# Carrying most of the next batch's setup inside the chunks of the batch before

### Which function is being tuned?

```python
t = re + 1j * im                      # cos / sin of 16 angles per token
acc = jnp.prod(t, axis=-1)
h = concatenate([stack([acc.real, acc.imag], -1) @ kernel + bias, txt], axis=1)
q, k, v = split(layernorm(h) @ Wqkv + bqkv)     # 16 heads
q_l, k_l = means of q, k over each landmark's 66 tokens
attn1 = softmax(q @ k_l.T); attn2 = softmax(q_l @ k_l.T); attn3 = softmax(q_l @ k.T)
h = h + (attn1 @ (pinv(attn2, 6 steps) @ (attn3 @ v))) @ Wout + bout
h = h + ffn(layernorm(h))             # experts, gelu
```

### What does the change do?

The first batch's setup stays as it is, apart from the order of a few steps. For each later batch the text rows are normalised in the landmark loop of the batch before; in its chunk 0 the text rows are transposed, the coefficients `cf` are made, the landmark sums are formed and the text's queries and keys projected; in chunk 1 the landmark projections and the text's values follow. These use PSUM banks 7 and 6 beside the chunk's own values and output projections, and ScalarE copies the transposed rows, the sums and the projections out of PSUM (VectorE did the first two before). The parts in `tc` are made in chunk 7, and the coefficient tiles are transposed and copied in the ninth chunk and behind it, in banks 0, 1 and 2. For batches 1 and 2 the masked tables and the query table are made behind the ninth chunk as well; for batch 3 they stay in the setup. `qlt` becomes a view into `qkv_x`, so the masked tables are made from SBUF and not from PSUM. The sine functions of the next batch stand ahead of the copy of `xt`. The points of batches 2 and 3 are loaded one batch earlier. The routing's small sums move from the start of batch 1 to the end of batch 0.

Tables, banks and loads:

```diff
-        qkv_x = sb("qkv_x", [P, 3 * D])
+        qkv_x = sb("qkv_x", [P, 4 * D])
+        qkl = qkv_x[:, 3 * D:4 * D].rearrange("p (n j) -> p n j", n=4)
+        qlt, klt = qkl[:, 0:2, :], qkl[:, 2:4, :]
         qk_xt = sb("qk_xt", [P, 4, P])
...
-            return isinstance(v, int) and v == 0
+        COEF_AHEAD = (0, 1, 2, 3, 4, 5, 6, 8, 7)
+
+        def coef_bank(b, i):
+
+            if first(b):
+                return COEF_BANKS[i % 4]
+            return i % 2 if i < 6 else 2
+
+        def coef_count(b, i):
+
+            return C9 * b + (i if first(b) else COEF_AHEAD.index(i)) + 1
+
+        def text_bank(b):
+
+            return 2 if first(b) else 7
+
...
+            mixed.insert(3, ("text rows",))
...
 
-            load_points(2)
+            load_points(3)
...
-            load_points(3)
```

ScalarE:

```diff
+            def text_turned(b):
+
+                act.wait_ge(S["txnt_ps"], b + 1)
+                act.activation(txn_t[:, :, :], ps[:, text_bank(b), 0:256].rearrange("p (k c) -> p k c", k=2),
+                               ACT.Copy).then_inc(S["txnt_sb"], 1)
+
+            def landmark_sums(b):
+
+                act.wait_ge(S["lm_ps"], b + 1)
+                act.activation(lm_c[:, :], ps[:, text_bank(b), 256:256 + LM], ACT.Copy).then_inc(S["lm_sb"], 1)
+
+            def text_values(b):
+
+                act.wait_ge(S["v_ps"], b + 1)
+                if first(b):
+                    act.activation(qkv_x[:, 512:768], ps[:, 4, 0:256], ACT.Copy).then_inc(S["qkx_sb"], 1)
+                else:
+                    act.activation(qkv_x[:, 512:1024], ps[:, 6, :], ACT.Copy).then_inc(S["qkx_sb"], 1)
+
+            def setup_sequence(b, last):
+                if first(b):
+                    for i in range(0, C9, 2):
+                        coefficient_rows(b, i)
+                    text_values(b)
                 for i, (g, bank) in enumerate(G_ORDER):
                     act.wait_ge(S["g_ps"], 2 * b + i + 1)
                     act.activation(g[:, :], ps[:, bank, :], ACT.Copy).then_inc(S["g_first"], 1)
                     if i == 0:
                         act.wait_ge(S["s2_sub"], b + 1)
                         act.activation(s2[:, :, :], s2[:, :, :], ACT.Exp).then_inc(S["s2_exp"], 1)
+                if not last:
+                    sines(b + 1)
                 act.wait_ge(S["xt_ps"], b + 1)
                 act.activation(xt, pinv_bank(0), ACT.Copy).then_inc(S["xt_sb"], 1)
...
+                ahead = b + 1 < NB and k == CH
+                text = b + 1 < NB and k == 0
                 group(b, k, 0, 0, w)
                 group(b, k, 0, 1, w)
+                if text:
+                    text_turned(b + 1)
                 if prev:
                     u_copy(b, k - 1, 1, 1 - par, 512)
+                if ahead:
+                    coefficient_rows(b + 1, 0)
                 group(b, k, 0, 2, w)
                 group(b, k, 0, 3, w)
                 if before:
                     out_copy(b, k - 2, par, 0, i)
+                if ahead:
+                    coefficient_rows(b + 1, 2)
                 group(b, k, 1, 0, w)
                 group(b, k, 1, 1, w)
+                if text:
+                    landmark_sums(b + 1)
+                if b + 1 < NB and k == 1:
+                    text_values(b + 1)
                 u_copy(b, k, 0, par, w)
+                if ahead:
+                    coefficient_rows(b + 1, 4)
                 group(b, k, 1, 2, w)
                 group(b, k, 1, 3, w)
                 if before:
                     out_copy(b, k - 2, par, 1, i)
+                if ahead:
+                    coefficient_rows(b + 1, 6)
 
...
+                u_copy(b, CH, 1, 0, P)
                 out_copy(b, CH - 1, 1, 0, CH // 2 - 1)
-                u_copy(b, CH, 1, 0, P)
+                if not last:
+                    coefficient_rows(b + 1, CH)
                 out_copy(b, CH - 1, 1, 1, CH // 2 - 1)
```

VectorE:

```diff
+                if first(b) or b == NB - 1:
+                    masked(b, ql_bd, qlt, "qlbd_ready")
+                    masked(b, kl_bd, klt, "klbd_ready")
+                split_g(b, 0)
...
+                text_residual()
...
-                    own[1, 1] = [coefficients]
-                    own[CH - 1, 1] = [landmark_coefficient_parts]
-                    own[CH, 1] = own.get((CH, 1), []) + [lambda: residual_coefficient_parts(True)]
+                    own[0, 3] = [lambda: coefficients(b + 1)]
+                    own[0, 2] = [lambda: text_bias(b + 1)]
+                    own[CH - 1, 0] = [landmark_coefficient_parts]
+                    own[CH - 1, 1] = [lambda: residual_coefficient_parts(True)]
 
...
+                elif not last:
+                    masked(b + 1, ql_bd, qlt, "qlbd_ready")
+                    masked(b + 1, kl_bd, klt, "klbd_ready")
+                if not last:
+                    coefficient_rows(b + 1, CH - 1)
+                if b == 0:
+                    partition_sums()
```

TensorE:

```diff
+            def coefficients_ahead(b, i):
+
+                if i == 0:
+                    pe.wait_ge(S["tc_ready"], b + 1)
+                elif i in (2, 4):
+                    pe.wait_ge(S["coef_act"], 5 * b + i // 2)
+                elif i in (3, 5):
+                    pe.wait_ge(S["coef_dve"], 4 * b + i // 2)
+                elif i == 6:
+                    pe.wait_ge(S["p1_ready"], 8 * C9 * b)
+                elif i > 6:
+                    pe.wait_ge(S["coef_act"], 5 * b + (4 if i == CH else 5))
+                coefficient_rows(b, i)
+
...
+            def query_table(b):
+
+                pe.wait_ge(S["coef_act"], 5 * b + (5 if first(b) else 3))
+                pe.wait_ge(S["qlbd_ready"], b + 1)
+                for hh in range(2):
+                    for e in range(2):
+                        ins = pe.matmul(ps[half_rows(e), 0, 256 * hh:256 * hh + 256], mt[:, 2 + hh, :],
+                                        half_of(ql_bd, hh, e), start=True, stop=True)
+                ins.then_inc(S["g_ps"], 1)
+
+            def setup_sequence(b):
+
+                if first(b):
+                    setup_first(b)
+                if first(b) or b == NB - 1:
+                    query_table(b)
+                pe.wait_ge(S["klbd_ready"], b + 1)
+                pe.wait_ge(S["coef_dve"], 4 * b + 4)
+                for hh in range(2):
+                    for h in range(2):
+                        heads = kl_bd[:, hh, :, :].rearrange("p (a h) j -> p h a j", h=2)[:, h, :, :]
+                        ins = pe.matmul(ps[half_rows(h), 1, 256 * hh:256 * hh + 256], qlt[:, hh, :], heads, start=True,
+                                        stop=True)
+                ins.then_inc(S["s2_ps"], 1)
                 for n in range(4):
                     ins = pe.transpose(ps[:, 5, 128 * n:128 * n + 128], qkv_x[:, 128 * n:128 * n + 128], ident)
                 ins.then_inc(S["qkxt_ps"], 1)
...
+                ahead = b + 1 < NB
+                turned = ahead and k == CH
                 if k == 0:
                     landmark_values(b, 1)
                 else:
+                    if ahead and k == 1:
+                        pe.wait_ge(S["qkx_bias"], b + 2)
                     values(b, k - 1, 1, 512)
+                if ahead and k == 0:
+                    text_turned(b + 1)
+                if turned:
+                    coefficients_ahead(b + 1, 0)
+                    coefficients_ahead(b + 1, 1)
                 next_rows(1)
                 scores(b, k, 0, (2, 3), w, text)
                 if k == 0:
                     mixed_values(b, 1)
+                if ahead and k == 2:
+                    pe.wait_ge(S["qkx_sb"], b + 2)
                 if before:
                     project(b, k - 2, par, 0, (0, 1))
+                if turned:
+                    coefficients_ahead(b + 1, 2)
+                    coefficients_ahead(b + 1, 3)
                 next_rows(2)
                 scores(b, k, 1, (0, 1), w, text)
+                if ahead and k == 0:
+                    pe.wait_ge(S["z_ready"], 2 * b + 2)
+                    pe.wait_ge(S["txnt_sb"], b + 2)
+                    landmark_sums(b + 1)
+                if ahead and k == 1:
+                    landmark_projections(b + 1)
+                    text_part(b + 1, ps[:, 6, 0:256], 512, 256, "v_ps")
                 values(b, k, 0, w)
+                if ahead and k == 0:
+                    pe.wait_ge(S["lm_sb"], b + 2)
+                    text_part(b + 1, ps[:, 7, :], 0, 512, "qk_ps")
+                if turned:
+                    coefficients_ahead(b + 1, 4)
+                    coefficients_ahead(b + 1, 5)
                 next_rows(3)
                 scores(b, k, 1, (2, 3), w, text)
                 if before:
...
                 if b == NB - 2:
+                    pe.wait_ge(S["coef_act"], 5 * b + 8)
+                    pe.wait_ge(S["coef_dve"], 4 * b + 7)
                     turn_rows(0)
                 project(b, CH - 1, 1, 0, (0, 1))
+                if b + 1 < NB:
```

(159 more changed lines are left out.)

14 lines of the change are left out of this document (5 added, 9 removed).

### What did one profiled run look like?

How to read it: one execution, slowest core, us unless ns; L and a number is a source line. 1 busy time by engine, 2 the same in 40 slices (tenths; PEclk the granted TensorE clock), 3 DMA queues, 4 the chain that set the end, 5 groups by cost and what they waited for, 6 DMA issues and landing times.

```text
span 1123.4 us, 23208 instructions
## 1 busy us (share of the span) xinstructions
PE 947.6 (84%) x10044; PEld 512.1 (46%) x10044; DVE 706.2 (63%) x1115; ACT 509.9 (45%) x831; POOL 247.4 (22%) x349
## 2 busy tenths in 40 slices
PE   3568898999787887998778979989999967887998
PEld 1346442345563422345545323456666645532345
DVE  7878634885685348875966378842323396636984
ACT  1034564564335555552345645533333323563553
POOL 6514000000550000003750004603545220001220
PEclk9588998999888989999789989999999999997999
DMA  8000000001200001013030003334666310001342
GB/s 339 6 1 2 2 1 1 38 39 57 87 2 2 2 1 38 39 57 106 2 95 2 1 1 120 143 121 144 216 206 200 139 42 3 3 1 38 116 138 80
DMA packets 27919, 73.89 MB, mean 66 GB/s; under 512 B 5285, under 2 KB 6569, under 8 KB 27690
## 3 DMA queue, kind: packets, MB, share of 16 engines
q1 hardware_dynamic: 19754, 48.29, 11.8%
q0 software_dynamic: 8064, 24.13, 6.8%
HBM read 36.22 MB, written 36.18 MB: 64 GB/s over the span
## 4 chain that ended last, share of the span: by engine, by line
PE 52%; DVE 20%; issue 5%; ACT 4%; DMA 1%; POOL 0%; SPq 0%; DVEq 0%; ACTq 0%
PE ps L1800 7%; PE ps L1633 7%; DVE arena L1168 5%; DVE m3part L1091 4%; PE ps L1903 4%; PE ps L1919 4%; PE ps L1620 3%; PE ps L1780 3%; PE ps L1784 3%; PE ps L1593 2%; PE ps L1731 2%; ACT prob L800 2%; PE ps L1586 2%; PE ps L1763 2%; DVE r_all L1192 2%
## 5 line engine op out<-in xcount | busy, mean ns | idle before, releaser
L1168 DVE TENSOR_REDUCE arena<-ps 128x16 bf16<-128x1024 f32 x132 | 161.0, 1220 | 88.5 <-PE ps L1731 78.4
L1091 DVE TENSOR_REDUCE m3part<-ps 128x2 f32<-128x1024 f32 x128 | 154.3, 1221 | 59.3 <-PE ps L1586 59.2
L842 ACT ACTIVATE prob<-ps 128x512 f32<-128x512 f32 (+1 forms) x288 | 147.8, 560 | 60.5 <-PE ps L1763 54.7
L800 ACT ACTIVATE prob<-ps 128x1024 f32<-128x1024 f32 x128 | 126.6, 1023 | 74.8 <-PE ps L1593 74.6
L1633 PE MATMUL ps<-arena 64*64 64x64 f32 x3840 | 136.7, 228 | 6.5 <-DVE arena L1135 3.1
L1633 PEld LDWEIGHTS ps<-arena 64*64 64x64 f32 x3840 | 125.9, 142 | 29.5 <-issue 12.7
L809 ACT ACTIVATE arena<-ps 128x512 f32<-128x512 f32 x96 | 56.9, 596 | 90.0 <-PE ps L1633 89.0
L464 POOL TENSOR_TENSOR arena<-xb,sb_const 128x512 f32<-128x512 f32 x7 | 7.7, 1097 | 390.9 <-DMA xb<-x 390.7
L902 ACT ACTIVATE prob<-ps 128x512 f32<-128x512 f32 x96 | 52.0, 595 | 81.2 <-PE ps L1903 81.2
L1586 PE MATMUL ps<-coef_t,g 64*128 64x512 bf16 x256 | 52.1, 425 | 41.0 <-DVE m3part L1091 34.9
L855 ACT ACTIVATE out_sb<-ps 128x512 f32<-128x512 f32 x64 | 38.2, 597 | 95.2 <-PE ps L1800 95.2
(11 more groups left out here) (293 smaller groups left out, 1427.9 us busy)
## 6 DMA issues: line engine op xcount, KB each, us to landing
out<-out_sb SPq DMA_DIRECT2D x32, 512.0 KB, 2.7
rows_dram<-o_even SPq DMA_DIRECT2D x12, 512.0 KB, 8.2
y_dram<-prob SPq DMA_DIRECT2D x12, 512.0 KB, 3.3
arena<-out SPq DMA_DIRECT2D x6, 512.0 KB, 5.3
ql_bd<-rows_dram SPq DMA_DIRECT2D x6, 512.0 KB, 5.4
kl_bd<-rows_dram SPq DMA_DIRECT2D x6, 512.0 KB, 5.5
arena<-out SPq DMA_DIRECT2D x8, 256.0 KB, 2.9
out<-arena SPq DMA_DIRECT2D x8, 256.0 KB, 2.0
```

The source lines that it names most:

```text
L800: act.activation(p3[:, a:a + 2, :].rearrange("p n (e c) -> p e n c", e=2), ps[:, bank:bank + 2, :].rearrange("p e (n c) -> p e n c", n=2), ...
L842: act.activation(p1[:, g, pp, 0:w], ps[:, 2 + pp % 2, 0:w], ACT.Exp).then_inc(S["p1_ready"], 1)
L1091: ins = dve.tensor_reduce(m3part[:, p:p + 2, u % CH], ps[:, bank:bank + 2, :], AX.X, ALU.max)
L1168: dve.tensor_reduce(halves[:, :, MAXROW:MAXROW + 8], ps[:, 0:2, :].rearrange("p a (h c) -> p a h c", c=LM), AX.X, ALU.max).then_inc(S["s1m ...
```

### What were the times without the change?

| | before |
|---|---|
| median of 3 runs | 1119.5 us |
| lowest, highest | 1116.01, 1120.82 us |
| the profiled execution, its own time | 1126.27 us |
| span of the profile | 1123.4 us |
| TensorE busy | 947.6 us (84%) |
| VectorE busy | 706.2 us (63%) |
| ScalarE busy | 509.9 us (45%) |
| GpSimd busy | 247.4 us (22%) |
| share of the chain that ended last: TensorE, VectorE, ScalarE | 52%, 20%, 4% |
| mean granted TensorE clock | 0.931 |

### What was predicted before the run?

No single busy engine was taken to bound each batch's start, but a serial setup before the landmark loop. 1119.5 - 34 (setup off the path) + 15 (given back) gives about 1100 us, range 1086 to 1112.

### Did it help?

New time over old: 0.9926, so faster.

The changed kernel took 1109.88 us (median of 5 runs, 1106.10 to 1114.01) beside 1119.5 us of the kernel before: ratio 0.9926, 95% interval 0.9897 to 0.9956. On a second chip it took 1110.39 us (6 runs) beside 1118.49 us: 0.9927, 0.9898 to 0.9957. So it is faster by 0.7%, 8 to 10 us; the forecast was 19.5 us.

What follows compares the result with a forecast made beforehand.

Steps and rivals of the forecast that it cites:

- The setup that leaves the path: Between batches: 12.5 us of serial setup leave at each of two boundaries, about 9 us before batch 3; together 34 us.
- What comes back: First two chunks, ninth chunk and tail: gaps take about half the moved TensorE work; 5 us given back per boundary, 15 in all.
- The row that the prediction read for these two chunks: First two chunks: TensorE busy 27.74 of 33 us, where some 6 us of work per boundary goes.
- The tail: Ninth chunk and tail: take some 4 us of transposes; TensorE busy 6.68 of 8.4 us, waiting for ScalarE between output projections.
- The sine functions: Ahead of the copy starting the pseudo-inverse: they delay its first step, before its second; nothing counted.
- The way to a slower kernel: Chunks: in-order queues stall, banks 6 and 7 shared; 14 us lost in each of three batches gives 1128 us; slower 0.06.

### Why was the prediction wrong?

**Main cause of the measured outcome.** The change took 35.5 us of serial setup off the path between batches, and 26.0 us came back in the batches before: 19.6 us in the first two chunks and 6.4 us in the ninth chunk and the tail, over three batches. That leaves 9.5 us; measured were 9.6 us (1119.5 to 1109.9, ratio 0.9926). What came back is TensorE's moved work at its full length: its busy time rose by 17.4 us in the first two chunks and by 8.8 us in the ninth chunk and the tail, 26.2 us together.

**The setup that leaves the path: right.** The forecast was 12.5 us at each of two boundaries and 9 us at the third, 34 us. The traces show 13.4, 12.2 and 9.9 us, 35.5 us.

**What comes back: the step that failed.** The prediction said that idle gaps of TensorE would take half of the moved work, 5 us given back per batch, 15 in all. It was 8.7 us per batch, 26.0 in all. The amount of work was forecast nearly right, 10 us per batch beside 8.7 measured; the half that gaps were to take was nothing in sum. In chunks 0 and 1 of batch 1 TensorE's busy time rose by 5.97 us and the stretch by 6.5; the idle time, 7.20 us before, was 7.73 us after, and over three batches it rose from 21.4 to 23.6 us. With the moved matmuls done twice in the same places the kernel took 17 us more, with the idle time at 7.93 us; with them nearly left out it took 9 us less, with 7.94 us. So the idle time there belongs to waits that the moved work, where it was placed, doesn't fill, and placed otherwise it did fill some (next paragraph). The Trainium skill, "PSUM — Partial Sum Buffer", section "Engine vs sequencer instructions", says that matmuls start and complete in program order. The trace agrees: on the chain of the changed kernel the chunk's first values stand behind the moved sums, from 413.38 us on, though they don't need them. The row that the prediction read for these two chunks, 27.74 us busy of 33, runs from 412 to 445 us; chunks 0 and 1 are 406.80 to 433.45, with 19.45 us busy of 26.65. So there was more idle time than it read, and it went unfilled all the same.

**A wait that the prediction didn't have.** In front of the landmark sums TensorE waited 1.33 us for VectorE's second mixed-value copy, with the chunk's own values queued behind; in the changed kernel's timeline it is the bracket of this row:

```profile
411.45 1.93 PE L1621 MATMUL ps<-sb_member,cf 128*32 128x64 f32 x64 [1.33 <-DVE z_bd L1249]
```

With the sums behind those values, and the text's projection behind the next row scores, the kernel took 1103.5 us, 7 us less than the changed kernel with the same work; chunks 0 and 1 became 5.9 us shorter over three batches and TensorE's idle time in those of batch 1 fell from 7.73 to 5.53 us. That is more than the one wait of 1.33 us, and how much is due to the sums and how much to the projection was not told apart.

**The length of the sums.** They were taken at their length in the setup. The chain of the kernel before has them at 1.10 us, that of the changed kernel at 1.93 us. Here are the stretches of the sums, in the kernel before:

```profile
288.48:289.60 1.12, 1.12 (x65) 1.03 (x66) 0.60 (x2) 0.40 (x2) 0.96 (x3) 1.00 1.04 421
```

and in the changed kernel:

```profile
411.45:413.38 1.93, 1.93 (x68) 1.90 (x72) 0.00 (x0) 0.00 (x0) 0.00 (x0) 0.50 0.00 0
```

The granted clock (the column after GpSimd's) is 1.00 in the one, 2.4 GHz, and 0.50 in the other, 1.2 GHz. In the 8.15 us of chunk 0 ahead of them TensorE was busy for only 4.77 us; in the setup the projections and 33 transposes stood right ahead of them. The low clock itself is no product of the change: chunk 0 had such a stretch in the kernel before,

```profile
410.00:416.00 6.00, 4.64 (x36) 1.65 (x36) 2.83 (x7) 1.88 (x4) 0.00 (x0) 0.50 0.00 0
```

and has it in the changed one:

```profile
408.20:414.20 6.00, 4.67 (x92) 3.07 (x96) 2.13 (x6) 1.31 (x3) 0.00 (x0) 0.50 0.00 0
```

Before, it lay on the chunk's first values, and now it lies on the sums. So in batch 1 the 0.83 us came back: the values, behind the sums, took 1.60 + 0.86 us on the chain where they had taken 1.86 + 1.51 us. In batch 0 they took 1.71 + 1.71 us, and its two chunks grew by 7.7 us where those of batch 1 grew by 6.5.

**The tail.** There gaps did exist, in front of the output projections: TensorE's idle time fell from 1.86 to 0.72 us in batch 1's. That filled 1.1 us of 3.1 us of added work (16.87 - 13.76), about a third; over three batches 2.3 of 8.8 us. The idle time that was added in the first two chunks, 2.2 us, cancels it.

**What each part was worth.** With the query and masked tables alone put back the kernel took 1116.5 us, so by the medians that part brought 7 us, though the setups of its trace are only 6.4 us longer together; it ran beside the last output projections and cost 0.4 us in the tail of batch 1 and 0.8 us in that of batch 0. With the text and landmark work put back as well it took 1126.2 us, 9 us over the kernel before. So the coefficient tiles alone, moved to the ninth chunk, were a loss in this order of the setup: the setups of batches 1 and 2 stayed at 16 to 17 us without them and the tails were 5.2 us longer over three batches. The chains of batch 1's setup show why it hardly shrank: in the kernel before, the tiles' transposes and copies stood on the chain for only 0.24 + 1.69 us, the rest beside other work; without them the values' projection and its copy stand on it for 0.93 + 0.61 us. The stretches of the traces account for 3.4 of the 9 us; the rest stays open.

**The sine functions.** Nothing was counted for their place. The four loops took 417.7 us before and 418.0 us after the change, but in other profiled executions of kernels with the sine functions in their new place 413.0 to 419.6 us, so a small effect wouldn't show, and no run tested it alone.

**The way to a slower kernel.** The prediction named 14 us lost per batch to waits in the chunks. Such waits came, but small: TensorE's idle time in the first two chunks grew by 0.5 to 1.0 us per batch. The 8.7 us that came back per batch are not of that kind, they are nearly all work.

### What carries over to other kernels?

In this kernel idle time of an engine was room for moved work only at the instructions where it waited. Before moving work, list those waits, and put the work directly at them, with all its own inputs ready; otherwise count it at full length. Look also at what stands behind it in the queue, since a wait of the moved work stops that too. And take its length at the clock of the place it moves to, together with the length of its neighbours: here the low clock that the sums met was what the values had met before.

### What did the runs show of the hardware that was not expected?

The same 64 TensorE instructions of the landmark sums took 1.10 us at a granted clock of 1.00 and 1.93 us at 0.50, a difference of 0.83 us; in batches 0 and 2 they took 1.93 us too. The Trainium skill, "TensorE: Matmul & The Clock Gate", section "What's actually happening", describes two clock states, 1.2 and 2.4 GHz; the two stretches agree. In chunks 0 and 1 of batches 0, 1 and 2 the mean granted clock was 0.81 each time before the change; with the moved work there once it was 0.80, 0.85 and 0.89, and with it there twice 0.88, 0.87 and 0.83. So the clock of a batch didn't simply follow the amount of work in it. The same instructions, moved in once, lengthened the stretch by 7.7, 6.5 and 5.3 us in the three batches, and TensorE's busy time in it by 7.0, 6.0 and 4.4 us.
